# A lookup-and-MLP kernel: table loads moved to SyncE's queue, six places for kept units, and four of nine small tables summed on TensorE

## The chip, the cores and the metric

The kernel runs on one core of a Trainium2 chip. The metric is the device time of one execution in microseconds, as a median over runs; one further execution was profiled, and the rows below come from that one. TensorE (PE in the profile, its weight loads PEld), VectorE (DVE), ScalarE (ACT), GpSimd (POOL) and SyncE (SP) each work through their own list of instructions in order and meet at semaphores.

## What is computed

39 embedding tables of 64 columns are looked up for 2048 rows. Only the sum over the 64 columns of each looked-up row is used. All 741 products of pairs of the 39 sums, with 16 dense columns, go through three matrix products.

```python
e = jnp.stack([tbl_0[ids[:, 0]], ..., tbl_38[ids[:, 38]]], axis=1)   # (2048, 39, 64)
s = jnp.sum(e, axis=-1)
z = s[:, _ROW] * s[:, _COL]                                          # 741 pairs
h = jnp.concatenate([z, dense_ctx], axis=1)
h = jnp.maximum(h @ W_top1 + b_top1, 0.0)
h = jnp.maximum(h @ W_top2 + b_top2, 0.0)
y = h @ W_top3
```

## The kernel before

Since only the sum of each table row counts, the 29 tables of 1000 or 1250 rows are summed whole and then looked up by matrix products. They are packed three or four to a **unit**, nine units q = 0 to 8. A unit is 128 partitions x 32 rows x 64 columns, 1 MB, loaded as one `piece` (six places, `PIECE_SLOTS`). The list `STREAM` says in which order the units are loaded. The ten larger tables are gathered by GpSimd with indirect DMAs (L465), later partly replaced by streaming five of them in `strips` (L451, L557, L817).

**Summing.** VectorE sums half a unit in one reduction (L523); `ON_VECTOR` gives the turn at which each half is done. Units 4 and 7 are summed by ScalarE, one row of 64 at a time (L809), spread over the turns that `ON_SCALAR` names. VectorE then makes the unit's `table` (L536, L538, L546, functions `split_sums` and `place`).

**Looking up.** The batch is cut into four parts of 512. A **turn** n handles one unit and one part; there are 36, four to a unit, except that the last two units give one turn each first (n = 28, 29) and the other six at the end. For a turn:

- TensorE: `select_inputs` (L939, for the turn two ahead), which ScalarE makes into `onehot` (L774), then `select` (L948, two matmuls), which leaves for each id 32 candidates, one per low digit of the id.
- VectorE: `keep` (L586) leaves in `kept` the candidate whose low digit is the right one. It compares with `low_spread`, the low digits copied over the partitions, and needs that unit's `low_spread` to have landed.
- TensorE: `collect` (L957) adds the kept candidates up; the four of a unit are done together, after the `select` of the next unit's second turn.

VectorE's order around a new unit is fixed: the last `keep` but one of unit q, then `split_sums(q+1)` and `place(q+1)`, then the last `keep`. TensorE's first `select` of unit q+1 waits for that table. `kept` has five places (`KEPT_RING`): `keep` of turn n waits until turn n-5 is collected.

**The start.** The low digits come from `ids_T` (L406), are cut out by VectorE (L508), written to DRAM as `low_dram` (L413) and read back nine times, each spread over 96 or 128 partitions (`low_spread`, L417). ScalarE issues the loads of the first six pieces in one go (L902), as soon as the ids have landed; SyncE issues the last three (L402) after all nine `low_spread`.

**After the lookups** come eight steps of pair products, transposes and the matrix products (L992, L1016, L1153), with gathers and streamed strips beside them; nothing in them depends on the summing of the units except through the time at which the lookups end.

Of the kernel before, what the change touches and what calls it, by code (L numbers as in the profile page):

```python
# [31 lines left out]
P = 128  # L32
# [6 lines left out]
D = 64  # L39
# [24 lines left out]
ON_SCALAR = {4: (5, 9), 7: (15, 11)}  # L64
ON_VECTOR = {0: (1, 0), 1: (1, 1), 4: (2, 0), 5: (2, 1), 8: (3, 0), 9: (3, 1), 16: (5, 0), 17: (5, 1),
             20: (6, 0), 21: (6, 1), 24: (8, 0), 25: (8, 1)}
STREAM = (0, 1, 2, 4, 3, 7, 5, 6, 8)
ROW_TURNS = {26: (0, 0), 27: (0, 1)}
A_RING = 2
HOT_RING = 3  # L70
SEL_RING = 3
KEPT_RING = 5
LANES = 32
# [78 lines left out]
def build(nc, ids, ids_T, dense, tables, small_rows, stream_rows, coef, const, w1, w2, b2, w3, rows_of_2, out):  # L152
# [8 lines left out]
    with ExitStack() as ctx:  # L161
# [24 lines left out]
        blocks = const_sb[:, 0:4 * NQ].rearrange("p (q j) -> p q j", j=4)  # L186
        fold = const_sb[:, 4 * NQ:4 * NQ + LANES]


# [34 lines left out]

        b2_w3_rows = sb("b2_w3_rows", [P, 2, N2])

# [58 lines left out]
        coef_made = sem("coef_made")  # L285
        piece_summed, row_summed = sem("piece_summed"), sem("row_summed")
        strip_summed, strip_row_summed = sem("strip_summed"), sem("strip_row_summed")
# [23 lines left out]
        def summed_by_vector(n):  # L311

            return 2 * sum(q not in ON_SCALAR for q in STREAM[:n + 1])

        def summed_by_scalar(n):
            return SMALL_LOW * sum(q in ON_SCALAR for q in STREAM[:n + 1])


# [63 lines left out]
        def _(sp):  # L382
            def wait_summed(n):

                if STREAM[n] in ON_SCALAR:
# [14 lines left out]
            def load_piece(n):  # L400
                wait_summed(n - PIECE_SLOTS)
                sp.dma_start(piece[:, n % PIECE_SLOTS, :], small_rows[STREAM[n]]).then_inc(  # L402
                    piece_in[n % PIECE_SLOTS], 16)
# [6 lines left out]
            sp.dma_start(high_ids, ids_T[LOOK:NG, :].rearrange("f (c b) -> (f c) b", b=QB)).then_inc(  # L410
                high_ids_in, 16)
            sp.wait_ge(low_digits_made, 1)
            sp.dma_start(low_dram.rearrange("f (c b) -> (f c) b", b=QB), low_digits).then_inc(  # L413
                low_written, 16)
            sp.wait_ge(low_written, 16)
            for q in range(NQ):
                sp.dma_start(low_spread[0:unit_rows(q), q, :],  # L417
                             low_dram[START[q]:START[q] + WIDTH[q], :].unsqueeze(0).broadcast_to(
                                 (SMALL_LOW, WIDTH[q], T * P))).then_inc(low_in[q], 16)
            sp.wait_ge(high_digits_made, 2)  # L420
            sp.dma_start(high_dram.rearrange("f (c b) -> (f c) b", b=QB), high_digits[:, :]).then_inc(
                high_written, 16)
            for n in range(PIECE_SLOTS, NQ):
                load_piece(n)
            w1_chunks = w1.rearrange("(k p) n -> p k n", p=P)
# [8 lines left out]
            sp.dma_start(w3_sb[:, :], w3).then_inc(small_in, 16)  # L434
            sp.dma_start(b2_w3_rows[:, :, :], rows_of_2).then_inc(small_in, 16)
            sp.wait_ge(high_written, 16)
# [16 lines left out]
            sp.wait_ge(y_made, STEPS - 1 + TT)
            sp.dma_start(out.rearrange("(p t) o -> p (t o)", t=T), y[:, :]).then_inc(y_out, 16)
# [30 lines left out]
        def _(dve):  # L485
# [42 lines left out]
            def split_sums(q):  # L528

                if q in ON_SCALAR:  # L530
# [5 lines left out]
                nc.vector.tensor_copy(sum_parts[:, q % 2, 0, :], sums[:, q, :]).then_inc(sums_split, 1)  # L536
                dve.wait_ge(sums_split, 2 * q + 1)
                nc.vector.tensor_tensor(sum_parts[:, q % 2, 1, :], sums[:, q, :],  # L538
                                        sum_parts[:, q % 2, 0, :].bitcast(f32),
                                        ALU.subtract).then_inc(sums_split, 1)  # L540
# [128 lines left out]
            def step(g):  # L669
# [15 lines left out]
                if late:  # L685
# [11 lines left out]
                    for t in range(TT):  # L697
                        last_h1_low(t)
                        if t > 0:
                            dve.wait_ge(small_in, 48)  # L700
                            last_y(t - 1)
# [66 lines left out]
        def _(act):  # L768
# [159 lines left out]
            for h in range(1, AHEAD):  # L928
                place_looked(h, back_rest[:, :, h, :], 0, NG, F, 2)
            act.wait_ge(small_in, 48)  # L930
            for g in range(STEPS - 1):
# [3 lines left out]
        def _(pe):  # L935
# [6 lines left out]
            def select(n, bank_):  # L942
# [231 lines left out]
            for n, (q, h) in enumerate(turns):  # L1174
# [75 lines left out]
def constants():  # L1250
# [7 lines left out]
    windows = np.zeros((P, 3, 2 * (LANES + 2)), np.float32)  # L1258
    own = np.zeros((P, 3), np.float32)
    for n, width in enumerate((3, 4, 1)):  # L1260
        windows[row, n, ONE_AT + row % width] = 1
        own[:, n] = row // width
    return np.concatenate([blocks.reshape(P, -1), fold, windows.reshape(P, -1), own], axis=1)

# [44 lines left out]
```

## Time and profile before

| | us |
|---|---|
| median of 3 runs (240.12 to 252.12) | 240.76 |
| the profiled execution | 242.58 |
| its span, first to last instruction | 240.8 |
| busy TensorE / VectorE / ScalarE / GpSimd | 184.5 / 143.6 / 112.7 / 125.3 |
| mean granted clock of TensorE | 0.894 |

The span is the part of the time that the trace resolves; 1.8 us lie around it. A busy share is an average over stages that have different limits, so it has to be read stage by stage. The clock figure is a share of full speed: 1.00 is 2.4 GHz, 0.50 is 1.2 GHz.

### The profile page before, as it was taken

To read this page: it belongs to the slowest core of one execution; us is meant where nothing else is said; L and a number is where in the kernel's file an instruction comes from. 1 tells how busy PE (TensorE), PEld (TensorE's weight loads), DVE (VectorE), ACT (ScalarE), POOL (GpSimd) and SP (SyncE) were. 2 spreads that over 40 slices of the span, in tenths; PEclk is the share of its full clock that TensorE was granted. 3 is DMA by queue.
4 is the path that set the end of the run, shared out by engine and by line. 5 is a ranking of instruction groups with operands and counts; after the bars stand their busy time and mean duration, and the time that the engine had idled before them with its cause. 6 is when DMAs were issued, how large, how long until landed. Compare 5 with 4: busy or idle time off the path is not lost.

```text
span 240.8 us, 3442 instructions
## 1 busy us (share of the span) xinstructions
PE 184.5 (77%) x1160; PEld 146.2 (61%) x1160; DVE 143.6 (60%) x222; ACT 112.7 (47%) x512; POOL 125.3 (52%) x136
## 2 busy tenths in 40 slices
PE   0536049877769957979818688989798999999993
PEld 0413024333432335979708578779787889999883
DVE  2152086979995757979717749819834813515415
ACT  0284025989753507637771755477343231422320
POOL 3777777770007777477777773774770672000000
PEclk9955555899985989999995979999999999999999
DMA  4899999363089424837926994510110010000000
GB/s 117 277 402 398 277 317 351 120 205 115 6 221 370 146 78 127 276 101 263 396 52 208 270 395 156 158 30 16 22 30 5 14 27 16 3 0 0 3 0 1
DMA packets 12604, 35.93 MB, mean 149 GB/s; under 512 B 3245, under 2 KB 4639, under 8 KB 11436
## 3 DMA queue, kind: packets, MB, share of 16 engines
q1 hardware_dynamic: 7628, 25.23, 31.2%
q0 software_dynamic: 4096, 4.20, 7.9%
q10 hardware_dynamic: 864, 6.29, 6.9%
q8 instruction: 9, 0.15, 0.3%
q14 instruction: 7, 0.06, 0.1%
HBM read 35.63 MB, written 0.08 MB: 148 GB/s over the span
## 4 chain that ended last, share of the span: by engine, by line
PE 49%; DVE 20%; DMA 18%; ACT 6%; issue 5%; SPq 0%; DVEq 0%; ACTq 0%
PE h_ps L1016 19%; PE looked_ps L957 6%; DMA low_dram<-kept 6%; DMA piece<-in_stream 6%; DVE strip_sums L557 5%; PE h_ps L948 4%; DMA low_spread<-low_dram 4%; ACT piece L817 4%; PE h_ps L1049 3%; PE zt_ps L992 3%; PE sel_ps L948 3%; DVE kept L586 3%; DMA kept<-in_ids_T 2%; DVE z L623 2%; DVE sums L523 2%
## 5 line engine op out<-in xcount | busy, mean ns | idle before, releaser
L465 POOL DMA_INDIRECT rows<-in_tbl,ids_sb x128 | 124.5, 973 | 74.5 <-issue 37.2
L1016 PE MATMUL h_ps<-zt_hi,w_hi 128*128 128x256 f32 x168 | 48.0, 286 | 1.3 <-DVE zt_lo L631 1.3
L1016 PE MATMUL h_ps<-zt_lo,w_hi 128*128 128x256 f32 x168 | 47.5, 283 | 0.0
L1016 PE MATMUL h_ps<-zt_hi,w_lo 128*128 128x256 f32 x168 | 47.5, 283 | 0.0
L1016 PEld LDWEIGHTS h_ps<-zt_hi,w_hi 128*128 128x128 f32 x168 | 32.3, 192 | 2.9 <-issue 2.4
L1016 PEld LDWEIGHTS h_ps<-zt_lo,w_hi 128*128 128x128 f32 x168 | 32.2, 192 | 0.5
L1016 PEld LDWEIGHTS h_ps<-zt_hi,w_lo 128*128 128x128 f32 x168 | 32.2, 192 | 0.0
L817 ACT ACTIVATE piece<-piece 128x64 f32<-128x64 f32 x120 | 28.8, 248 | 7.0 <-DMA piece<-in_stream 7.0
L557 DVE TENSOR_REDUCE strip_sums<-piece 128x25 f32<-128x1600 f32 (+1 forms) x15 | 26.6, 1788 | 0.0
L774 ACT ACTIVATE onehot<-a_ps 128x512 fp32r<-128x512 f32 x26 | 15.3, 589 | 19.9 <-PE a_ps L939 19.8
L646 DVE SCALAR_TENSOR_TENSOR h_lo<-h_ps,h_hi 128x512 fp32r<-128x512 f32 x14 | 9.6, 687 | 24.9 <-ACT h_hi L839 24.9
L948 PE MATMUL h_ps<-onehot,table 128*96 128x512 f32 (+1 forms) x48 | 18.9, 483 | 6.6 <-DVE table L546 6.6
L817 ACT ACTIVATION_READ_ACCUMULATOR piece<-piece 128x1 f32 x120 | 23.3, 194 | 0.0
L586 DVE SCALAR_TENSOR_TENSOR kept<-low_spread,const_sb,h_ps 96x512 f32<-96x512 uint8 (+1 forms) x24 | 17.6, 738 | 6.3 <-PE looked_ps L957 4.4
L939 PE MATMUL a_ps<-featT,coef_sb 69*128 69x512 f32 x26 | 13.5, 519 | 10.2 <-ACT onehot L774 7.2
L1016 PE MATMUL h_ps<-h_hi,w_hi 128*128 128x256 f32 x52 | 17.1, 328 | 5.2 <-DVE h_lo L646 5.2
L827 ACT ACTIVATE zt_hi<-zt_ps 128x512 fp32r<-128x512 f32 x20 | 11.3, 595 | 20.7 <-PE zt_ps L992 20.7
L523 DVE TENSOR_REDUCE sums<-piece 128x16 f32<-128x1024 f32 x14 | 16.8, 1208 | 6.7 <-DMA piece<-in_small 6.7
L839 ACT ACTIVATE h_hi<-h_ps 128x512 fp32r<-128x512 f32 x14 | 8.3, 594 | 26.4 <-PE h_ps L1016 26.4
L948 PE MATMUL sel_ps<-onehot,table 128*96 128x512 f32 (+1 forms) x24 | 9.6, 488 | 13.9 <-DVE kept L586 10.1
L992 PE MATMUL zt_ps<-ident,z 128*128 128x128 f32 x80 | 12.7, 301 | 9.0 <-DVE z L623 3.4
L939 PEld LDWEIGHTS a_ps<-featT,coef_sb 69*128 69x128 f32 x26 | 5.6, 216 | 20.9 <-ACT onehot L774 12.7
(120 smaller groups left out, 349.2 us busy)
## 6 DMA issues: line engine op xcount, KB each, us to landing
piece<-in_stream SPq DMA_DIRECT2D x10, 800.0 KB, 6.6
piece<-in_stream SPq DMA_DIRECT2D x10, 768.0 KB, 6.8
piece<-in_small ACTq DMA_DIRECT2D x6, 1024.0 KB, 14.3
piece<-in_small SPq DMA_DIRECT2D x3, 1024.0 KB, 12.2
rows<-in_tbl,ids_sb POOLq DMA_INDIRECT x128, 2.5
piece<-in_w SPq DMA_DIRECT2D x2, 768.0 KB, 6.2
low_spread<-low_dram SPq DMA_DIRECT2D x6, 192.0 KB, 9.6
low_spread<-low_dram SPq DMA_DIRECT2D x3, 256.0 KB, 9.6
```

Of the source, the lines that this page charges most:

```text
L465: nc.gpsimd.indirect_dma_start(out=rows[:, slot, t, f * D:(f + 1) * D], out_offset=None, in_=tables[f], in_offset=bass.IndirectOffsetOnAxi ...
L523: nc.vector.tensor_reduce(sums[:, q, now], piece[:, n % PIECE_SLOTS, :].rearrange("p (r d) -> p r d", d=D)[:, now, :], axis=AX.X, op=ALU.a ...
L557: nc.vector.tensor_reduce(strip_sums[:, i, first:last], piece[:, slot, 0:(last - first) * D].rearrange("p (r d) -> p r d", d=D), axis=AX.X ...
L586: nc.vector.scalar_tensor_tensor(out=kept[0:count, n % KEPT_RING, :], in0=spread, scalar=const_sb[0:count, own:own + 1], in1=bank_[0:count ...
L774: nc.scalar.activation(onehot[:, n % HOT_RING, :], bank_[:, :], ACT.Relu).then_inc(onehot_made, 1)
L817: nc.scalar.activation(there, there, ACT.Copy, accum_out=strip_sums[:, i, first + row:first + row + 1]).then_inc(strip_row_summed, 1)
L827: nc.scalar.activation(zt_hi[:, 2 * c * NB:2 * (c + 1) * NB], zt_banks[banks, c][:, :], ACT.Copy).then_inc(zt_hi_made, 1)
L939: nc.tensor.matmul(bank_[:, :], coef_sb[0:KF, u, :], featT[0:KF, h * QB:(h + 1) * QB], start=True, stop=True).then_inc(a_done, 1)
L948: last = nc.tensor.matmul(bank_[0:count, :], part, onehot[:, n % HOT_RING, :], start=(half == 0), stop=(half == 1))
L957: nc.tensor.matmul(looked_ps[group * LANES:(group + 1) * LANES, :], const_sb[0:count, start:start + LANES], kept[0:count, n % KEPT_RING, : ...
L992: last = nc.tensor.transpose(zt_banks[banks, c][:, (k * TT + t) * P:(k * TT + t + 1) * P], z[:, parity, t, (2 * c + k) * P:(2 * c + k + 1) ...
L1016: last = nc.tensor.matmul(out_ap, lhs[a][:, k, m * P:(m + 1) * P], rhs[b][:, k * NB:(k + 1) * NB], start=(k == 0 and (a, b) == terms[0]), ...
```

## The change

1. SyncE issues all nine pieces, in turn with the `low_spread` copies: piece 0 ahead of the wait for the low digits, piece 1 behind the `low_dram` write, and from q = 1 on one piece behind each `low_spread`. ScalarE issues none. The write of `high_dram` moves behind all of these.
2. Units 1, 3, 5 and 8 (`ON_TENSOR`) are summed by TensorE. The host lays them out with two rows x 64 columns on the partitions; 16 matmuls, each with 128x128 of the piece as weights and two columns of ones (`pair_ones`), leave the 32 sums in a bank of PSUM. They are done in two halves of eight (`sum_on_tensor`), behind the `select` of the first and second turn of the unit before. VectorE sums only units 0, 2 and 6 now; unit 6 at turns 19 and 20.
3. `STREAM` has unit 5 ahead of unit 7. `kept` has six places. For its room `b2_w3_rows` is laid over the place of `low_spread[:, 0]` and loaded at the end.

```diff
-ON_VECTOR = {0: (1, 0), 1: (1, 1), 4: (2, 0), 5: (2, 1), 8: (3, 0), 9: (3, 1), 16: (5, 0), 17: (5, 1),
-             20: (6, 0), 21: (6, 1), 24: (8, 0), 25: (8, 1)}
-STREAM = (0, 1, 2, 4, 3, 7, 5, 6, 8)
+ON_VECTOR = {4: (2, 0), 5: (2, 1), 19: (6, 0), 20: (6, 1)}
+ON_TENSOR = (1, 3, 5, 8)
+STREAM = (0, 1, 2, 4, 3, 5, 7, 6, 8)
-KEPT_RING = 5
+KEPT_RING = 6
...
+            load_piece(0)
             sp.wait_ge(low_digits_made, 1)
             sp.dma_start(low_dram.rearrange("f (c b) -> (f c) b", b=QB), low_digits).then_inc(
                 low_written, 16)
+            load_piece(1)
             sp.wait_ge(low_written, 16)
             for q in range(NQ):
                 sp.dma_start(low_spread[0:unit_rows(q), q, :], ...).then_inc(low_in[q], 16)
+                if 1 <= q and q + 1 < NQ:
+                    load_piece(q + 1)
...
-            for n in range(PIECE_SLOTS, NQ):
-                load_piece(n)
...
-            act.wait_ge(low_ids_in, 16)
-            for n in range(PIECE_SLOTS):
-                act.dma_start(piece[:, n, :], small_rows[STREAM[n]]).then_inc(piece_in[n], 16)
...
+            def sum_on_tensor(q, half):
+                n = piece_of(q)
+                if half == 0:
+                    pe.wait_ge(piece_in[n % PIECE_SLOTS], 16 * (n // PIECE_SLOTS + 1))
+                    if summed_by_tensor(q) > 2:
+                        pe.wait_ge(sums_split, 2 * ON_TENSOR[summed_by_tensor(q) - 3] + 2)
+                for c in range(half * SMALL_LOW // 4, (half + 1) * SMALL_LOW // 4):
+                    last = nc.tensor.matmul(sums_of(q)[:, 2 * c:2 * c + 2],
+                                            piece[:, n % PIECE_SLOTS, c * P:(c + 1) * P], pair_ones,
+                                            start=True, stop=True)
+                if half == 1:
+                    last.then_inc(tensor_summed, 1)
...
                 select(n, sel_banks[n % SEL_RING])
+                for of in ON_TENSOR:
+                    first = min(first_turn(of), FIRST_DONE - 1)
+                    if n in (first - 4, first - 3):
+                        if n == 0:
+                            pe.wait_ge(featT_made, 1)
+                            pe.wait_ge(const_in, 16)
+                        sum_on_tensor(of, n - first + 4)
```

On SyncE, at the start of the program, before the change (`low_ids` is shown by the room it lies in, `kept`):

```order
L410 DMA looked_T<-in_ids_T 20x512
L413 DMA low_dram<-kept 116x512
L417 DMA low_spread<-low_dram 96x1x2048 x5
L417 DMA low_spread<-low_dram 128x1x2048 x3
L417 DMA low_spread<-low_dram 96x1x2048
L421 DMA high_dram<-high_digits 20x512
L402 DMA piece<-in_small 128x2048 x3
```

and after it:

```order
L428 DMA looked_T<-in_ids_T 20x512
L420 DMA piece<-in_small 128x2048
L433 DMA low_dram<-kept 116x512
L420 DMA piece<-in_small 128x2048
L438 DMA low_spread<-low_dram 96x1x2048 x2
L420 DMA piece<-in_small 128x2048
L438 DMA low_spread<-low_dram 96x1x2048
L420 DMA piece<-in_small 128x2048
```

The pieces now stand in one line with the digits, where six of them had been on ScalarE's queue.

On TensorE, from the last `select` of unit 1 to the third of unit 2 (turns 7 to 10), before:

```order
L948 MATMUL h1_ps0<-onehot,table 96x512 x2
L939 MATMUL a_ps<-featT,coef_sb 128x512
L948 MATMUL h1_ps1<-onehot,table 96x512 x2
L939 MATMUL h2_ps<-featT,coef_sb 128x512
L948 MATMUL sel_ps<-onehot,table 96x512 x2
L957 MATMUL looked_ps<-kept,const_sb 32x512 x4
L939 MATMUL a_ps<-featT,coef_sb 128x512
L948 MATMUL h1_ps0<-onehot,table 96x512 x2
```

and after:

```order
L968 MATMUL h1_ps0<-onehot,table 96x512 x2
L959 MATMUL a_ps<-featT,coef_sb 128x512
L968 MATMUL h1_ps1<-onehot,table 96x512 x2
L980 MATMUL zt_ps0<-const_sb,piece 128x2 x8
L959 MATMUL h2_ps<-featT,coef_sb 128x512
L968 MATMUL sel_ps<-onehot,table 96x512 x2
L980 MATMUL zt_ps0<-const_sb,piece 128x2 x8
L991 MATMUL looked_ps<-kept,const_sb 32x512 x4
L959 MATMUL a_ps<-featT,coef_sb 128x512
L968 MATMUL h1_ps0<-onehot,table 96x512 x2
```

Sixteen matmuls stand between the unit's first `select` and its third; the same is found at turns 0 and 1, 16 and 17, 24 and 25.

On VectorE, around the making of unit 5's table (turns 16 to 20), before:

```order
L586 SCALAR_TENSOR_TENSOR kept<-low_spread,const_sb,sel_ps 96x512
L523 TENSOR_REDUCE sums<-piece 128x16
L586 SCALAR_TENSOR_TENSOR kept<-low_spread,const_sb,h1_ps0 96x512
L523 TENSOR_REDUCE sums<-piece 128x16
L586 SCALAR_TENSOR_TENSOR kept<-low_spread,const_sb,h1_ps1 96x512
L586 SCALAR_TENSOR_TENSOR kept<-low_spread,const_sb,sel_ps 96x512
L536 CAST sum_parts<-sums 128x32
L538 TENSOR_TENSOR sum_parts<-sums,sum_parts 128x32
L546 TENSOR_TENSOR table<-sum_parts,const_sb 128x256
L586 SCALAR_TENSOR_TENSOR kept<-low_spread,const_sb,h1_ps0 96x512
L523 TENSOR_REDUCE sums<-piece 128x16
```

and after:

```order
L610 SCALAR_TENSOR_TENSOR kept<-low_spread,const_sb,h1_ps0 96x512
L610 SCALAR_TENSOR_TENSOR kept<-low_spread,const_sb,h1_ps1 96x512
L610 SCALAR_TENSOR_TENSOR kept<-low_spread,const_sb,sel_ps 96x512
L545 TENSOR_REDUCE sums<-piece 128x16
L560 CAST sum_parts<-zt_ps0 128x32
L562 TENSOR_TENSOR sum_parts<-zt_ps0,sum_parts 128x32
L570 TENSOR_TENSOR table<-sum_parts,const_sb 128x256
L610 SCALAR_TENSOR_TENSOR kept<-low_spread,const_sb,h1_ps0 96x512
L545 TENSOR_REDUCE sums<-piece 128x16
```

The two reductions of unit 5 are gone, and one of unit 6 has moved to stand directly ahead of the making of unit 5's table.

## Rows read from the trace of the kernel before

**Rows 1.** Engines by stretch (us:us, busy in it, granted clock, DMA share, GB/s).

```profile
13.00:43.70 30.70, 15.82 (x37) 7.95 (x37) 15.72 (x26) 12.78 (x52) 23.08 (x26) 0.50 1.01 344
43.70:71.00 27.30, 20.59 (x99) 10.31 (x98) 25.58 (x43) 23.08 (x117) 8.06 (x9) 1.00 0.42 119
71.00:77.80 6.80, 5.82 (x16) 2.26 (x16) 4.17 (x9) 1.66 (x4) 4.23 (x5) 0.50 0.97 348
```

**Rows 2.** Chain of what ended last, its start (start us, us, what).

```profile
7.03 14.67 DMA low_dram<-kept
21.72 9.46 DMA low_spread<-low_dram
```

**Rows 3.** DMA queues from 7 to 21 us (packets, MB, share of 16 engines).

```profile
q10 hardware_dynamic: 621, 4.59, 85.5%
...
q1 hardware_dynamic: 200, 0.25, 5.4%
```

**Rows 4.** DMA issues up to 5.5 us (KB each, us to landing).

```profile
ids_sb<-in_ids SPq DMA_DIRECT2D x1, 312.0 KB, 3.3
...
const_sb<-in_const SPq DMA_DIRECT2D x1, 137.5 KB, 8.6
```

**Rows 5.** TensorE's timeline, first selects of units 0, 2, 4, 5, 7, 8 [idle before].

```profile
17.79 1.17 PE L948 MATMUL sel_ps<-onehot,table 128*96 128x512 f32 x2 [1.08 <-DVE table L546]
...
42.89 1.05 PE L948 MATMUL h_ps<-onehot,table 128*96 128x512 f32 x2
...
53.79 0.67 PE L948 MATMUL h_ps<-onehot,table 128*96 128x512 f32 x2 [0.81 <-DVE table L546]
...
59.45 0.70 PE L948 MATMUL h_ps<-onehot,table 128*128 128x512 f32 x2 [1.48 <-DVE table L546]
...
71.50 1.19 PE L948 MATMUL h_ps<-onehot,table 128*128 128x512 f32 x2 [2.16 <-DVE table L546]
...
73.59 1.14 PE L948 MATMUL h_ps<-onehot,table 128*96 128x512 f32 x2 [0.48 <-DVE table L546]
```

**Rows 6.** The chain at the 1.2 GHz clock, unit 1 (start us, us, what).

```profile
35.29 1.14 PE h_ps L948 x2
36.43 0.43 PE h_ps L939
```

**Rows 7.** The chain at the 2.4 GHz clock, unit 3 up to unit 4's table.

```profile
48.80 0.68 PE sel_ps L948 x2
49.48 0.23 PE h_ps L939
49.71 0.46 PE h_ps L948 x2
50.16 0.99 PE looked_ps L957 x8
51.16 0.43 PE a_ps L939
51.59 0.47 PE h_ps L948 x2
...
53.27 0.38 DVE table L546
```

**Rows 8.** VectorE's timeline: sum of unit 0, then turns 17 to 19.

```profile
14.48 2.35 DVE L523 TENSOR_REDUCE sums<-piece 128x16 f32<-128x1024 f32 x2 [6.72 <-DMA piece<-in_small]
...
56.01 1.21 DVE L523 TENSOR_REDUCE sums<-piece 128x16 f32<-128x1024 f32 x1
57.14 0.73 DVE L586 SCALAR_TENSOR_TENSOR kept<-low_spread,const_sb,h_ps 96x512 f32<-96x512 uint8 x1
57.80 0.73 DVE L586 SCALAR_TENSOR_TENSOR kept<-low_spread,const_sb,sel_ps 96x512 f32<-96x512 uint8 x1
```

**Rows 9.** Float32 matmuls of one column with 128x128 weights: the chain, then their line.

```profile
109.72 0.94 PE h_ps L1153 x8
...
L1153 PEld LDWEIGHTS h_ps<-w_sb,h x56: 186/192/192, 109.6 to 235.0; 128*128 128x128 f32 x56
```

**Rows 10.** Weight loads of L948, min/median/max ns.

```profile
L948 PEld LDWEIGHTS h_ps<-onehot,table x48: 159/190/333, 18.8 to 85.0; 128*96 128x96 f32 x32, 128*128 128x128 f32 x16
```

**Rows 11.** The chain behind unit 8's first select, at the 1.2 GHz clock.

```profile
74.73 1.87 PE looked_ps L957 x8
76.60 0.73 PE a_ps L939
77.32 0.76 PE sel_ps L948 x2
```

More of the change, by code:

```diff
@@ L187, in build @@
         fold = const_sb[:, 4 * NQ:4 * NQ + LANES]
+        PAIR_ONES = 4 * NQ + LANES + 3 * 2 * (LANES + 2) + 3
+        pair_ones = const_sb[:, PAIR_ONES:PAIR_ONES + 2]
         WINDOW, OWN = {}, {}
@@ L223, in build @@
         w3_sb = sb("w3_sb", [P, M2])
-        b2_w3_rows = sb("b2_w3_rows", [P, 2, N2])
+        b2_w3_rows = low_spread[:, 0, 0:2 * N2 * 4].bitcast(f32).rearrange("p (a n) -> p a n", n=N2)
         h1_rows = kept[:, 0:TT, :]
@@ L279, in build @@
         dense_in, w2_in, small_in, y_out = sem("dense_in"), sem("w2_in"), sem("small_in"), sem("y_out")
+        rows_of_2_in = sem("rows_of_2_in")
         gathered_last = sem("gathered_last")
@@ L285, in build @@
         coef_made = sem("coef_made")
-        piece_summed, row_summed = sem("piece_summed"), sem("row_summed")
+        piece_summed, row_summed, tensor_summed = sem("piece_summed"), sem("row_summed"), sem("tensor_summed")
         strip_summed, strip_row_summed = sem("strip_summed"), sem("strip_row_summed")
@@ L311, in summed_by_vector, with summed_by_tensor, sums_of @@
         def summed_by_vector(n):
-            return 2 * sum(q not in ON_SCALAR for q in STREAM[:n + 1])
+            return 2 * sum(q not in ON_SCALAR and q not in ON_TENSOR for q in STREAM[:n + 1])
         def summed_by_scalar(n):
             return SMALL_LOW * sum(q in ON_SCALAR for q in STREAM[:n + 1])
+        def summed_by_tensor(q):
+            return ON_TENSOR.index(q) + 1
+        def sums_of(q):
+            if q in ON_TENSOR:
+                first = (ON_TENSOR.index(q) % 2) * SMALL_LOW
+                return zt_ps[0][:, first:first + SMALL_LOW]
+            return sums[:, q, :]
         LAST = NQ - 2
@@ L383, in wait_summed @@
             def wait_summed(n):
-                if STREAM[n] in ON_SCALAR:
+                if STREAM[n] in ON_TENSOR:
+                    sp.wait_ge(tensor_summed, summed_by_tensor(STREAM[n]))
+                elif STREAM[n] in ON_SCALAR:
                     sp.wait_ge(row_summed, summed_by_scalar(n))
@@ L400, in load_piece @@
             def load_piece(n):
-                wait_summed(n - PIECE_SLOTS)
+                if n >= PIECE_SLOTS:
+                    wait_summed(n - PIECE_SLOTS)
                 sp.dma_start(piece[:, n % PIECE_SLOTS, :], small_rows[STREAM[n]]).then_inc(
@@ L434, in _ @@
             sp.dma_start(w3_sb[:, :], w3).then_inc(small_in, 16)
-            sp.dma_start(b2_w3_rows[:, :, :], rows_of_2).then_inc(small_in, 16)
             sp.wait_ge(high_written, 16)
@@ L452, in _ @@
                     piece_in[slot], 16)
+            sp.wait_ge(kept_made, len(turns))
+            sp.dma_start(b2_w3_rows, rows_of_2).then_inc(rows_of_2_in, 16)
             sp.wait_ge(y_made, STEPS - 1 + TT)
@@ L528, in split_sums @@
             def split_sums(q):
-                if q in ON_SCALAR:
+                if q in ON_TENSOR:
+                    dve.wait_ge(tensor_summed, summed_by_tensor(q))
+                elif q in ON_SCALAR:
                     dve.wait_ge(row_summed, summed_by_scalar(piece_of(q)))
@@ L535, in split_sums @@
                     dve.wait_ge(table_made, q - 1)
-                nc.vector.tensor_copy(sum_parts[:, q % 2, 0, :], sums[:, q, :]).then_inc(sums_split, 1)
+                nc.vector.tensor_copy(sum_parts[:, q % 2, 0, :], sums_of(q)).then_inc(sums_split, 1)
                 dve.wait_ge(sums_split, 2 * q + 1)
-                nc.vector.tensor_tensor(sum_parts[:, q % 2, 1, :], sums[:, q, :],
+                nc.vector.tensor_tensor(sum_parts[:, q % 2, 1, :], sums_of(q),
                                         sum_parts[:, q % 2, 0, :].bitcast(f32),
@@ L699, in step @@
                         if t > 0:
-                            dve.wait_ge(small_in, 48)
+                            dve.wait_ge(rows_of_2_in, 16)
                             last_y(t - 1)
@@ L929, in _ @@
                 place_looked(h, back_rest[:, :, h, :], 0, NG, F, 2)
-            act.wait_ge(small_in, 48)
+            act.wait_ge(small_in, 32)
             for g in range(STEPS - 1):
@@ L1259, in constants @@
     own = np.zeros((P, 3), np.float32)
+    pairs = np.repeat(np.eye(2, dtype=np.float32), D, axis=0)
     for n, width in enumerate((3, 4, 1)):
@@ L1262, in constants @@
         own[:, n] = row // width
-    return np.concatenate([blocks.reshape(P, -1), fold, windows.reshape(P, -1), own], axis=1)
+    return np.concatenate([blocks.reshape(P, -1), fold, windows.reshape(P, -1), own,
+                           pairs], axis=1)
 def kernel(**inputs):
@@ L1287 @@
             small[q, base:].reshape(-1)[:flat.size] = flat
+        if q in ON_TENSOR:
+            small[q] = small[q].reshape(P, SMALL_LOW // 2, 2, D).transpose(2, 3, 1, 0).reshape(P, -1)
     stream = np.zeros((X, P, STREAM_ROWS * D), np.float32)
```

## The prediction, made before the changed kernel had run

> **What bounds the kernel now.** I read three views: the chain of what ended last, for where time goes at the start; the engines by stretch, for busy time and clock; and TensorE's timeline at each unit's first select, for what one unit costs. At the start the chain hangs on two DMAs: the low digits take 14.67 us to be written, the first spread copy another 9.46 us, and so the first keep starts at 31.2 us [rows 2]. Unit 0's sums were ready long before (VectorE finished them at 16.8, first select at 17.79) [rows 5, 8]. The digits are only a little data, and from 7 to 21 us ScalarE's queue q10 takes 85.5% of the DMA engines while SyncE's q1 gets 5.4% [rows 3]. The six pieces delay the digits.
>
> From there each unit is a cycle: first select, next first select. At 2.4 GHz unit 3's cycle runs from 48.80 to 53.79, 5.0 us, with no reduction on VectorE. On the chain it is TensorE 3.3 us (two selects, L939 twice, the collects, a third select), then keep, 0.66 us, and splitting and placing with their gaps, 1.1 us, before TensorE goes on [rows 5, 7]. TensorE idles only 0.81 us of it. Where VectorE also sums a unit, cycles are 5.7 to 5.9 (53.79 to 59.45; 42.89 to 48.80), since VectorE is full: four keeps of 0.66, two reductions of 1.13 (56.01 to 57.14), and the table [rows 5, 7, 8]. At 1.2 GHz unit 1 takes 7.6 (35.29 to 42.89), all TensorE [rows 5, 6]. So one VectorE sum costs only 0.7 to 0.9 us per unit at the full clock, and nothing at the half.
>
> **Part 1, the loads.** The constants, issued at 1.9, land 8.6 us later at 10.5 [rows 4]; piece 0 now stands behind them in the same queue. 1 MB at the some 400 KB/us that the engines moved in this stretch (the 4.59 MB of q10 in 14 us at 85.5%) takes 2.7 us; landing near 13.6, a little before 14.48 [rows 3, 8]. Unit 0's table then is 3.3 us later (14.48 to 17.79), so first select at 17.0 [rows 5, 8]. The digit write: at least 3.3 us like the ids, at most the 14.67 of before [rows 2, 4]; behind piece 0, I take a landing at 14.8. The spread: between 3.3 and 9.46 us; I take 6, since piece 1 stands ahead: 20.8. First keep at about 21 instead of 31.2, 10 us earlier. Later pieces come at 1.2 MB per unit with the spread copy, about 3.5 us, less than any cycle below, so none is waited for. SyncE waits in its row for pieces 6 to 8 until a place is summed, with spread copies 6 to 8 and the MLP weights behind; those are needed 20 turns later, and that costs nothing. ScalarE loses the issuing, off the path.
>
> **Part 2, the sums on TensorE.** Nearest row: L1153, also float32, also 128x128 weights, one column instead of two. The program has four such matmuls a step, the trace eight in 0.94 us, so each float32 matmul is two loads and two passes and takes 0.235 us [rows 9]. A half of eight is 1.87 us, a unit 3.7 us, at 2.4 GHz. At 1.2 GHz a weight load takes 333 instead of 190 ns, 1.75 times as long [rows 10]; between that (3.3 a half) and a doubling (3.7) I take 3.5. Bounds for a unit: 1.9 us if one load per matmul were enough at 2.4 GHz, 7.4 if all of it doubled.
> The Trainium skill ("TensorE: Matmul & The Clock Gate", LDWEIGHTS) lets a load of 128 columns take 128/1.2 ns, 107 ns. An estimate by it for 32 loads is 3.4 us a unit; the row, with 117 ns, is close.
> They stand between first and third select, and the third select is what the last keep before the next table waits for. So they lengthen the cycle by all of it, and save at most the 0.9 us of VectorE: TensorE's share of the cycle is 3.3 + 3.7 = 7.0, plus 1.8 of keep and table, 8.8.
>
> Cycle by cycle. **Start:** first select 17.0, at 1.2 GHz (the clock is at half from 13.0) [rows 1]: select 1.0, sum 3.5, L939 and select 1.3, sum 3.5, L939 and select 1.1: 27.4. Keep of turn 2 and the table 1.8 more: unit 1's first select at 29.2, against 35.29: 6.1 earlier [rows 6]. The digits' 10 us are only partly used; unit 1's sum is in their place. **Clock:** before, it rose at 43.7, 8.4 us after unit 1's first select and 11.7 after TensorE took up work at 32.0 [rows 1, 6]. Now TensorE is busy without a break from 17.0, so I let it rise at about 27, if sums count as work for it. **Unit 1:** at 2.4 GHz with VectorE's two reductions of unit 2: 5.9, 35.1. **Unit 2** with unit 3's sums: 8.8, 43.9. **Unit 3:** 5.0, 48.9. **Unit 4:** unit 5's sums, and unit 6's first reduction now stands on the path ahead of unit 5's table: 5.0 + 3.7 + 1.1 = 9.8, 58.7. **Unit 5:** 5.2, 63.9. **Unit 6** with unit 8's sums: 8.8, 72.7. Before, unit 7's first select was at 71.50 [rows 5]. The lead of 6.1 is gone: 1.2 behind. The cross-check is TensorE's busy time from 43.7 to 71: 20.6 of 27.3 us; three summed units add 11, more than the 6.7 us it idles [rows 1].
>
> **Behind that.** Before, TensorE had idled 2.16 us ahead of 71.50, and the clock was at half from 71.0 to 77.8 [rows 1, 5]. Unit 8's first select at 73.59 to the next at 77.32 took 3.7 us, of which 1.87 collects and 0.73 L939 [rows 5, 11]. At the full clock the same work is 0.68, 0.99 and 0.43, 1.6 us less, and the select behind it 0.3 less (0.76 against 0.47) [rows 7, 11]. Now TensorE idles 0.9 there, so I take the 1.9. Net 0.7 faster.
>
> **Part 3.** Six places for kept: the keep of a unit's second turn no longer waits for the collects, but the chain goes through the third select, which stands behind the collects on TensorE anyway; nothing at the full clock. The order of pieces 5 and 7 and the late load of two rows: nothing, as both have 20 us or more of room. If that cover were gone, a 1 MB load would cost its 2.7 us. The eight steps behind are moved as a whole.
>
> Sum: 242.6 us of the profiled execution (1.8 of it around the span) less 0.7 is 241.9. That execution is 1.8 above the median of the runs, so on the median's scale 240.76 - 0.7 = **240.1 us**, no change.
>
> **Rivals.**
> A. *Slower: the clock falls during the sums.* At 71.0 the clock fell after 2.16 us of idling in which the stretch before still had 1.7 us of matmuls; the sums stream only two columns a load, and no row shows whether that keeps the clock. If it does not, the start and unit 1 stay at half (29.2 + 7.6 = 36.8), and in units 2, 4 and 6 the clock falls some 3 us in: the rest of TensorE's 7.0 doubles, 12.6, 13.7, 12.6; units 3 and 5 then run mostly at half, 7.2 and 7.4. Unit 7 starts at 36.8 + 53.5 = 90.3, 18.8 late: 259.6 us. It turns slower by over 2% when two of the three fall. Against it: in the steps L1153 does not pull the clock down, but there full matmuls stand on either side.
> The Trainium skill's same page ("HAM oscillation — how this bites in real kernels") tells of a kernel whose short bursts of matmuls were parted by waits and whose clock fell at every tile. By that rule this rival is the likelier; the trace bears it out only for the wait before 71.0.
> B. *Only the long wait of unit 4 drops the clock.* TensorE idles 0.9 + 1.1 = 2.0 us there, nearly the 2.16. Unit 5 then takes 7.6, not 5.2: 242.5, still no change.
> C. *Faster: a sum is half as dear,* one load and pass each. Units 2, 4, 6 save 1.9 each, the start 3 more until the spread copy bounds it: 8.7 us off, 231.4.
> D. *The loads do not do what they should.* If write and spread take their 24.1 us also in one queue, the first keep is at 31 and at least 5 of the lead is lost: 245.
>
> **How the numbers follow.** Two per cent, 4.8 us, is about what can be told. Forecast with B 0.44, A 0.33, C 0.17, D 0.06. Range: from 234, where C begins, up to 260, just over A; the forecast's own range is 237 to 243. Faster: C and a little of the forecast's edge, 0.2. Same: 0.42. Slower: A, half of D, an edge of B, 0.38.
>
> **What would show it.** First keep at 20 to 22 us; L980 with 16 records of about 117 ns per half; unit 2's cycle at 8.8 with TensorE idle under 1 us; unit 4's a us longer than unit 2's; the clock at 1.00 from about 27 us to the end of the lookups. A clock at 0.50 inside units 2, 4, 6 is A. Records of L980 that are eight per half are C. What would make all of it wrong is if VectorE, not TensorE's third select, ended the cycles.

## The result and the profile after

The change made the kernel slower: 263.0 us in the median of 4 runs (261.92 to 267.67), against 243.5 for the kernel before in the same session. The ratio is 1.092, with a 95% interval of 1.085 to 1.100. The forecast was no change. Some executions of any kernel take some per cent longer than its fastest; the ratios, here and below, leave out those more than 1.5% above it, so a ratio need not be that of the medians. The profiled execution took 263.35 us, its span 261.5 us, 20.7 more than before's 240.8.

Here is the page of the changed kernel: the span, busy time by engine (us, share, instructions), TensorE and its granted clock in 40 slices, and the shares of the chain that ended last.

```profile
span 261.5 us, 3693 instructions
...
PE 219.3 (84%) x1288; PEld 177.2 (68%) x1288; DVE 135.4 (52%) x214; ACT 113.1 (43%) x512; POOL 126.1 (48%) x136
...
PE   1439999989899969579895396988978999999994
...
PEclk9999999996555599899999777999999999999999
...
PE 62%; DVE 16%; DMA 10%; ACT 6%; issue 4%; SPq 1%; DVEq 0%; ACTq 0%
```

TensorE's busy time went from 184.5 to 219.3 us. Four summed units were to add four times 3.7, or 15; it is 35. The page lists the sums themselves (L980, with its weight loads) and the lookups, so the next thing to read is how long one of each takes. The same operations by line, with min/median/max ns and the first and last start:

```profile
L980 PEld LDWEIGHTS zt_ps<-const_sb,piece x128: 187/333/337, 19.5 to 88.3; 128*128 128x128 f32 x128
L980 PE MATMUL zt_ps<-const_sb,piece x128: 167/352/354, 19.9 to 88.4; 128*128 128x2 f32 x128
```

The median weight load takes 333 ns. That is the value which a load had before at the half clock, while 190 was the one at the full clock [rows 10]. So most of the 128 sums ran at 1.2 GHz. The stretches between the points at which the durations change say where (us:us, length, busy time and records of each engine, clock, DMA share, GB/s):

```profile
20.20:54.50 34.30, 34.06 (x117) 24.16 (x118) 12.86 (x24) 14.27 (x76) 25.94 (x28) 1.00 0.84 285
54.50:61.30 6.80, 6.00 (x37) 3.82 (x36) 4.25 (x8) 4.77 (x26) 0.00 (x0) 0.99 0.72 257
61.30:92.10 30.80, 29.47 (x103) 20.00 (x102) 10.85 (x18) 10.95 (x53) 0.00 (x0) 0.50 0.34 111
92.10:109.10 17.00, 11.82 (x49) 4.58 (x47) 13.55 (x24) 7.46 (x16) 11.12 (x11) 1.00 0.25 70
```

The clock column of the first row must not be believed. This execution's clock record shows nothing before 54.5, and there the view prints 1.00. The durations say otherwise, as TensorE's timeline shows (start us, us, what, and in brackets the idle time before):

```profile
28.45 1.05 PE L968 MATMUL h_ps<-onehot,table 128*96 128x512 f32 x2
...
38.98 1.14 PE L968 MATMUL h_ps<-onehot,table 128*96 128x512 f32 x2 [0.19 <-DVE table L570]
39.91 3.40 PE L980 MATMUL zt_ps<-const_sb,piece 128*128 128x2 f32 x16
43.75 1.05 PE L968 MATMUL sel_ps<-onehot,table 128*96 128x512 f32 x2
...
54.48 0.63 PE L968 MATMUL h_ps<-onehot,table 128*96 128x512 f32 x2
...
59.23 1.84 PE L980 MATMUL zt_ps<-const_sb,piece 128*128 128x2 f32 x16
61.30 1.05 PE L968 MATMUL h_ps<-onehot,table 128*96 128x512 f32 x2
62.16 3.41 PE L980 MATMUL zt_ps<-const_sb,piece 128*128 128x2 f32 x16
...
71.95 1.19 PE L968 MATMUL h_ps<-onehot,table 128*128 128x512 f32 x2 [1.23 <-DVE table L570]
...
93.93 0.71 PE L968 MATMUL h_ps<-onehot,table 128*128 128x512 f32 x2 [0.88 <-DVE table L570]
```

A pair of selects takes 1.05 us until 54.48, and 0.63 from there. So TensorE stood at half clock from the start to 54.5, rose, and fell again at 61.3, in the sums for unit 5: the first half of eight matmuls takes 1.84, the second 3.41. Between 20.2 and 54.5 it was occupied for 34.06 of 34.30 us. It idled hardly at all, and still was not given the full clock. Before, it rose at 43.7 [rows 1].

One thing here is not explained by the sums. From 28.0 to 40.1 there is none of them: TensorE did lookups alone, with 0.2 us of idling, and stayed at half clock for these 12 us. From 65.5 to 80.7 it was the same, with 1.3 us of idling. Before, lookups had the full clock 8.4 us after unit 1's first select.

The chain in unit 2's cycle, where the forecast had 8.8 us (start us, us, what):

```profile
38.98 1.14 PE h_ps L968 x2
40.12 3.20 PE zt_ps L980 x16
43.32 0.64 PE h_ps L959
43.95 0.85 PE sel_ps L968 x2
44.81 3.20 PE zt_ps L980 x16
48.01 1.87 PE looked_ps L991 x8
49.88 0.73 PE a_ps L959
50.61 0.85 PE h_ps L968 x2
...
53.21 1.14 PE sel_ps L968 x2
```

It is TensorE from end to end, 14.2 us, of which the sums are 6.4. Compare [rows 7]: the collects take 1.87 instead of 0.99. The half clock nearly doubles not only the sums but what stands between them.

And the start: the chain up to unit 0's first select, then VectorE's first keep.

```profile
2.71 12.91 DMA piece<-in_small
...
15.65 2.36 DVE sums L545 x2
...
18.96 1.17 PE sel_ps L968 x2
20.12 3.21 PE zt_ps L980 x16
```

```profile
20.25 0.74 DVE L610 SCALAR_TENSOR_TENSOR kept<-low_spread,const_sb,sel_ps 96x512 f32<-96x512 uint8 x1 [0.27 <-PE sel_ps L968]
```

The loads did what they should: the first keep starts at 20.25 and waits for its select, no longer for the digits [rows 2]. But the 11 us are not used. The sums for unit 1 now stand on TensorE instead, and unit 1's first select is at 31.23, only 4.1 earlier than before [rows 6].

### The profile page after: what moved, and what is told of

Its sections match the earlier page's. It is cut to its first block, busy times and chain, and to the rows that moved or that the text cites. A ratio compares the mean times of both kernels' runs of the same rounds, so it can differ in the third digit from the quotient of the medians.

```text
span 261.5 us, 3693 instructions
## 1 busy us (share of the span) xinstructions
PE 219.3 (84%) x1288; PEld 177.2 (68%) x1288; DVE 135.4 (52%) x214; ACT 113.1 (43%) x512; POOL 126.1 (48%) x136
## 4 chain that ended last, share of the span: by engine, by line
PE 62%; DVE 16%; DMA 10%; ACT 6%; issue 4%; SPq 1%; DVEq 0%; ACTq 0%
PE h_ps L1050 18%; PE zt_ps L980 9%; PE looked_ps L991 7%; PE h_ps L968 6%; DMA piece<-in_stream 5%; DMA piece<-in_small 5%; DVE strip_sums L581 5%; PE sel_ps L968 4%; ACT piece L841 3%; PE h_ps L1083 3%; PE a_ps L959 3%; PE zt_ps L1026 3%; PE h_ps L959 2%; DVE z L647 2%; PE h_ps L1187 2%
## 5 line engine op out<-in xcount | busy, mean ns | idle before, releaser
L487 POOL DMA_INDIRECT rows<-in_tbl,ids_sb x128 | 125.3, 979 | 94.5 <-DVE s L616 54.5
L610 DVE SCALAR_TENSOR_TENSOR kept<-low_spread,const_sb,h_ps 96x512 f32<-96x512 uint8 (+1 forms) x24 | 17.8, 742 | 32.0 <-PE h_ps L968 32.0
L980 PEld LDWEIGHTS zt_ps<-const_sb,piece 128*128 128x128 f32 x128 | 27.4, 315 | 1.8 <-issue 0.3
L980 PE MATMUL zt_ps<-const_sb,piece 128*128 128x2 f32 x128 | 25.7, 331 | 0.0
L968 PE MATMUL h_ps<-onehot,table 128*96 128x512 f32 (+1 forms) x48 | 21.9, 551 | 4.3 <-DVE table L570 4.2
L959 PE MATMUL a_ps<-featT,coef_sb 69*128 69x512 f32 x26 | 15.5, 595 | 9.2 <-ACT onehot L798 6.6
L959 PEld LDWEIGHTS a_ps<-featT,coef_sb 69*128 69x128 f32 x26 | 6.5, 249 | 22.5 <-issue 10.0
## 6 DMA issues: line engine op xcount, KB each, us to landing
piece<-in_small SPq DMA_DIRECT2D x9, 1024.0 KB, 13.2
```

What stands on the lines that cost most here:

```text
L487: nc.gpsimd.indirect_dma_start(out=rows[:, slot, t, f * D:(f + 1) * D], out_offset=None, in_=tables[f], in_offset=bass.IndirectOffsetOnAxi ...
L610: nc.vector.scalar_tensor_tensor(out=kept[0:count, n % KEPT_RING, :], in0=spread, scalar=const_sb[0:count, own:own + 1], in1=bank_[0:count ...
L959: nc.tensor.matmul(bank_[:, :], coef_sb[0:KF, u, :], featT[0:KF, h * QB:(h + 1) * QB], start=True, stop=True).then_inc(a_done, 1)
L980: last = nc.tensor.matmul(sums_of(q)[:, 2 * c:2 * c + 2], piece[:, n % PIECE_SLOTS, c * P:(c + 1) * P], pair_ones, start=True, stop=True)
```

## The experiments

Three questions: which of the two parts costs the time; whether the sums cost it by their own length or through the clock; and whether the first part alone is worth something. Kernels of one session share the runs of the kernel before: 243.9 us in the median of 7 for the first four, 243.6 of 17 for the next three, 245.6 of 11 for the last two.

### Each part alone

**paced_only** keeps the loads and the six places, and lets VectorE sum as before:

```diff
-ON_VECTOR = {4: (2, 0), 5: (2, 1), 19: (6, 0), 20: (6, 1)}
-ON_TENSOR = (1, 3, 5, 8)
+ON_VECTOR = {0: (1, 0), 1: (1, 1), 4: (2, 0), 5: (2, 1), 8: (3, 0), 9: (3, 1), 16: (5, 0), 17: (5, 1),
+             20: (6, 0), 21: (6, 1), 24: (8, 0), 25: (8, 1)}
+ON_TENSOR = ()
```

> The changed kernel's loads and six places, but all units summed as before (VectorE and ScalarE). Theory 1, the loads bring what their part of the forecast said: first keep at 20 to 21 us, unit 1's first select at about 25.7 (before 35.3), cycles behind it as before, so 9 to 10 us off: 231, ratio 0.96. Rival, paced pieces arrive late and VectorE waits for units 2, 3 and 5: a wait for in_small of over 1 us at more than one reduction, 236 or more.

Measured: 237.76 us (235.77 to 242.0), ratio 0.981 with 0.961 to 1.000, so a gain of up to 4%, or nearly none. Unit 1's first select is at 25.19, so here the early digits are used, 10 us of them. Unit 7's is at 63.87. Some of the 10 is lost on the way, and ScalarE's and TensorE's timelines show one place:

```profile
28.68 0.26 ACT L834 ACTIVATE piece<-piece 128x64 f32<-128x64 f32 x1 [4.81 <-DMA piece<-in_small]
```

```profile
30.03 0.50 PE L960 MATMUL a_ps<-featT,coef_sb 69*128 69x512 f32 x1 [2.48 <-ACT onehot L799]
```

ScalarE waits 4.81 us for unit 4's piece, whose sums are queued ahead of the next `onehot`, and TensorE then waits 2.48 for that. The clock falls to half with it, as the stretches show:

```profile
23.80:30.60 6.80, 3.32 (x17) 1.36 (x16) 5.40 (x9) 1.99 (x14) 5.26 (x6) 0.99 1.02 346
30.60:37.50 6.90, 6.76 (x20) 2.50 (x18) 5.67 (x9) 6.80 (x43) 5.09 (x6) 0.51 1.03 357
37.50:51.10 13.60, 10.50 (x52) 5.52 (x49) 10.97 (x22) 12.43 (x69) 10.25 (x12) 1.00 1.03 361
```

The DMA share is at 1.02 there: the pieces come no faster than the engines carry them, beside the gathers.

**sums_only** keeps the sums on TensorE and takes the loads and places of the kernel before:

```diff
-KEPT_RING = 6
+KEPT_RING = 5
...
+            act.wait_ge(low_ids_in, 16)
+            for n in range(PIECE_SLOTS):
+                act.dma_start(piece[:, n, :], small_rows[STREAM[n]]).then_inc(piece_in[n], 16)
```

> Four units summed on TensorE, but loads as before (ScalarE issues six) and five places. Theory 1, the sums also keep the clock at 1.2 GHz: units 2 to 6 take the 14, 5.5, 13, 8 and 14 us of the changed kernel, 265 us or more. Theory 2, the sums cost only their own 3.4 us a unit at 2.4 GHz and the half clock has another cause (the earlier start): the clock is at 1.00 from about 44 us on, 247 to 249 us.

Measured: 265.79 us (263.0 to 266.04), ratio 1.092 with 1.077 to 1.108. So the sums carry the whole loss. The ratio is that of the whole change, 1.092: what the loads give back beside the sums is too small to be told. This kernel's clock record begins early. It has the half clock from 12.9 to 64.1 without a break, through a unit 3 without sums, and then the full clock for only 3.4 us, as unit 5's sums begin:

```profile
12.90:64.10 51.20, 44.05 (x140) 28.44 (x141) 19.96 (x37) 22.38 (x105) 31.17 (x34) 0.50 0.75 251
64.10:67.50 3.40, 3.40 (x29) 3.19 (x27) 0.74 (x1) 1.67 (x12) 0.00 (x0) 0.99 0.00 0
```

### The sums with more columns

**wide_sums** is the changed kernel in which each sum matmul streams the two columns of ones 64 times over, 128 columns instead of 2. Order, weight loads and number of instructions are the same. The 126 extra results are written into the PSUM columns behind and never used. A half then takes 1.78 us at the full clock instead of 1.68, so if length were the matter, this kernel could only be slower.

```diff
-                    last = nc.tensor.matmul(sums_of(q)[:, 2 * c:2 * c + 2],
-                                            piece[:, n % PIECE_SLOTS, c * P:(c + 1) * P], pair_ones,
+                    last = nc.tensor.matmul(zt_ps[0][:, at + 2 * c:at + 2 * c + P].rearrange("p (r j) -> p r j", j=2),
+                                            piece[:, n % PIECE_SLOTS, c * P:(c + 1) * P],
+                                            pair_ones.unsqueeze(1).broadcast_to((P, P // 2, 2)),
```

> The changed kernel with 128 columns streamed in each of the sums' matmuls instead of two (the pair of ones read 64 times; the extra results are written and never used). Weight loads, order and waits stay. Theory 1, the clock is low because two streamed columns do not count as work: now it rises by about 30 us and stays, summed units take 8.4 us instead of 14, 240 to 245 us. Theory 2, the clock follows weight loads or the waits between: it stays as in the changed kernel, 263 us, or more if the wider matmul is itself longer than the weight load.

Measured: 245.59 us (243.59 to 249.74), ratio 1.013 with 0.993 to 1.032. More work on the busiest engine gave back 17.4 of the 19.5 us. L980 in this kernel, and its stretches:

```profile
L980 PEld LDWEIGHTS zt_ps<-const_sb,piece x128: 187/190/337, 19.4 to 71.2; 128*128 128x128 f32 x128
L980 PE MATMUL zt_ps<-const_sb,piece x128: 270/273/422, 19.8 to 71.3; 128*128 128x128 f32 x128
```

```profile
24.50:58.70 34.20, 28.93 (x172) 19.24 (x171) 20.54 (x38) 23.17 (x129) 22.51 (x24) 1.00 0.95 322
58.70:68.90 10.20, 10.10 (x36) 6.43 (x35) 4.83 (x9) 4.46 (x22) 0.00 (x0) 0.51 0.31 104
```

In a stretch as long as the changed kernel's first, TensorE is occupied for less (28.93 us against 34.06), gets 172 records done instead of 117, and has the full clock. Part of that difference in occupied time is an effect of the clock, since at the half one the same work takes longer. But the two kernels differ only in the columns that each sum streams and writes, so it is this that decides between the half clock and the full one here. It is not shown why lookups alone, which stream 512 columns at a time, stayed at half clock for 12 us in the changed kernel. The chain in unit 2:

```profile
34.38 0.68 PE h_ps L968 x2
35.07 1.78 PE zt_ps L980 x16
36.85 0.23 PE h_ps L959
37.08 0.46 PE sel_ps L968 x2
37.55 1.78 PE zt_ps L980 x16
39.33 0.99 PE looked_ps L992 x8
...
42.46 0.37 DVE table L570
...
42.96 0.67 PE sel_ps L968 x2
```

A cycle of 8.6 us: this is the forecast's cycle, with its wait for VectorE's table at the end. The clock falls once, at 58.7, behind this wait ahead of unit 5:

```profile
57.71 0.70 PE L968 MATMUL h_ps<-onehot,table 128*128 128x512 f32 x2 [2.00 <-DVE table L570]
```

That is what rival B said, so the next kernel takes the reduction out of this wait. **wide_moved** is wide_sums with unit 6's reductions a turn later, where they do not stand ahead of unit 5's table:

```diff
-ON_VECTOR = {4: (2, 0), 5: (2, 1), 19: (6, 0), 20: (6, 1)}
+ON_VECTOR = {4: (2, 0), 5: (2, 1), 20: (6, 0), 21: (6, 1)}
```

> As wide_sums, but unit 6's two reductions at turns 20 and 21 instead of 19 and 20. In wide_sums TensorE idled 2.0 us ahead of unit 5's table and the clock was at half from 58.7 to 68.9. Theory (the forecast's rival B), that wait of 2.0 us takes the clock down: without it TensorE idles 0.9 us, the clock stays at 1.00 to the end of unit 6, and unit 7's first select comes 5 us or more earlier than 75.3; 239 to 241 us. Rival, only the reduction's own 1.1 us goes: 244 us and the clock still falls near 59.

Measured: 241.10 us (238.74 to 245.46, 11 runs), ratio 0.995 with 0.990 to 0.999. The wait is 0.87 and the clock stays up through the lookups. The profiled execution took 245.5 us, but it lost its time behind them: 171.2 us from unit 8's first select on, against 164.4 in wide_sums.

```profile
56.12 0.70 PE L968 MATMUL h_ps<-onehot,table 128*128 128x512 f32 x2 [0.87 <-DVE table L570]
```

```profile
23.00:70.40 47.40, 40.70 (x244) 27.16 (x242) 28.60 (x53) 30.72 (x158) 23.68 (x25) 1.00 0.88 293
```

The traces do not give a length of wait from which the clock falls. It fell to half with a wait of 1.47 us ahead of 50.82 in paced_only, and not with one of 1.48 ahead of 59.45 before [rows 5], nor with one of 1.99 ahead of 31.12 in paced_fill (below).

The cycles of all these, as differences of first selects in us (of before, the forecast and rival A, and three traces):

| | before | forecast | rival A | after | wide_sums | wide_moved |
|---|---|---|---|---|---|---|
| unit 0 starts | 17.8 | 17.0 | 17.0 | 19.0 | 18.9 | 18.9 |
| unit 0 | 17.5 | 12.2 | 12.2 | 12.3 | 9.9 | 9.1 |
| unit 1 | 7.6 | 5.9 | 7.6 | 7.8 | 5.6 | 5.6 |
| unit 2 (sums) | 5.9 | 8.8 | 12.6 | 14.2 | 8.6 | 8.6 |
| unit 3 | 5.0 | 5.0 | 7.2 | 5.5 | 5.0 | 5.3 |
| unit 4 (sums) | 5.7 | 9.8 | 13.7 | 13.2 | 9.8 | 8.6 |
| unit 5 | 5.7 | 5.2 | 7.4 | 7.7 | 7.1 | 5.7 |
| unit 6 (sums) | 6.4 | 8.8 | 12.6 | 14.3 | 10.6 | 8.7 |
| unit 7 starts | 71.5 | 72.7 | 90.3 | 93.9 | 75.3 | 70.4 |

### The first part, and what can be had with it

**paced_five** is paced_only with `KEPT_RING = 5`, for what the sixth place is worth.

> As paced_only, but five places for kept units. Forecast's step: the sixth place is worth nothing at the full clock, the same time as paced_only within 1 us. Rival: with VectorE full in five of the cycles, the keep that no longer waits for the collects is worth 0.5 us or so a unit, paced_five 2 to 4 us slower than paced_only.

Measured: 239.41 us (236.44 to 240.74), ratio 0.983 with 0.968 to 0.998, beside paced_only's 0.981 with 0.961 to 1.000. No difference can be told.

Two kernels go at ScalarE's wait for unit 4's piece. **paced_late_rows** starts unit 4's sums two turns later, and **paced_swap** loads unit 4 ahead of unit 2, both from paced_only:

```diff
-ON_SCALAR = {4: (5, 9), 7: (15, 11)}
+ON_SCALAR = {4: (7, 8), 7: (15, 11)}
```

> As paced_only, but ScalarE sums unit 4 at turns 7 to 14 instead of 5 to 13. In paced_only ScalarE waited 4.8 us for that piece (it landed at 28.7), and TensorE idled 2.5 us with the clock at 0.50 behind it. Theory, that wait is what is left on the path of the paced loads: TensorE's idle time at 27.5 to 30 is under 0.5 us, unit 2's first select at 31 (33.0 in paced_only), and the clock does not fall there: 2 to 4 us less than paced_only, 234 or below. Rival, four rows a turn make ScalarE the bound at turns 7 to 14 and give it back: same as paced_only.

```diff
-ON_VECTOR = {0: (1, 0), 1: (1, 1), 4: (2, 0), 5: (2, 1), 8: (3, 0), 9: (3, 1), 16: (5, 0), 17: (5, 1),
+ON_VECTOR = {0: (1, 0), 1: (1, 1), 5: (2, 0), 6: (2, 1), 8: (3, 0), 9: (3, 1), 16: (5, 0), 17: (5, 1),
-STREAM = (0, 1, 2, 4, 3, 5, 7, 6, 8)
+STREAM = (0, 1, 4, 2, 3, 5, 7, 6, 8)
```

> As paced_only, but unit 4's piece is loaded ahead of unit 2's, and unit 2 is summed by VectorE one turn later (turns 5 and 6). Theory, ScalarE no longer waits but VectorE does, for a piece landing at 28.6: unit 2's table 1 us earlier than in paced_only at best, 1 us less in all. Rival, it is later than in paced_only, since a reduction of 1.1 us now stands behind the landing on the path: 1 to 2 us more.

Measured: paced_late_rows 235.73 us (230.64 to 239.56, 6 runs), ratio 0.959 with 0.945 to 0.973; paced_swap 238.47 us (236.8 to 239.23), ratio 0.987 with 0.979 to 0.995. In the traces ScalarE's wait is 2.01 in the first and 1.48 in the second. For the first this is not the work of the change alone: another execution of the same kernel (paced_late_again, below) has 4.07. There ScalarE came to the wait 1.0 us sooner, as the clock had risen at 22.4 and not at 28.4, and the piece landed 1.0 later. The expectation that the clock would then not fall missed too: it fell at 38.9 in the one and at 32.9 in the other. The interval of paced_late_rows overlaps paced_only's, so a gain over it is not shown. And paced_swap only moves the late piece: now TensorE waits 4.64 us for unit 2's table.

```profile
34.11 1.14 PE L969 MATMUL h_ps<-onehot,table 128*96 128x512 f32 x2 [4.64 <-DVE table L571]
```

Last, the lesson on the clock turned round. **paced_fill** is paced_late_rows with 29 matmuls more, of 512 columns, on TensorE behind the last select ahead of each of units 2 to 8, where it waits for a table. They write into a bank of PSUM that is free at that time, and their results are never used.

```diff
+IDLE_FILL = {2: 2, 3: 4, 4: 3, 5: 3, 6: 5, 7: 8, 8: 4}
...
+                for unit, count in IDLE_FILL.items():
+                    if n == first_turn(unit) - 1:
+                        for _ in range(count):
+                            nc.tensor.matmul(zt_ps[0][:, :], coef_sb[0:KF, q, :], featT[0:KF, 0:QB],
+                                             start=True, stop=True)
```

> As paced_late_rows, with unused float32r matmuls of 512 columns (2 to 8 of them, 0.23 us each at 2.4 GHz) put behind the last select of each unit from 1 on, where TensorE waits for the next table. Nothing else changes and their results are never read. Theory, the clock follows streamed work: with the waits filled it does not fall at 38.9 and 66.2 as in paced_late_rows, unit 4's first select comes 2 us earlier and the whole is 2 to 4 us shorter: 231 to 233 us. Rival, the fill stands in the way of the select_inputs behind it, and what the clock gives is lost: same or slower than paced_late_rows.

Beside it on the same chip ran paced_late_rows once more, as **paced_late_again**:

> paced_late_rows once more, on the same chip as paced_fill, so that the two can be compared: ratio 0.95 to 0.97 to the kernel before, paced_fill 1 to 2% below it.

Measured: paced_fill 230.47 us (228.61 to 236.22, 6 runs), ratio 0.949 with 0.939 to 0.960; paced_late_again 238.88 us (230.4 to 242.6, 6 runs), ratio 0.956 with 0.943 to 0.969. The medians are 8.4 us apart, the ratios by less than 0.01. By the ratios, paced_fill is faster than the kernel before by 4 to 6%, but its lead over paced_late_rows is not shown. What the trace does show is the clock, up through a stretch in which it fell at 30.6, 51.1 and 64.6 in paced_only and at 38.9 and 65.9 in paced_late_rows:

```profile
24.00:66.00 42.00, 35.90 (x166) 19.46 (x166) 36.72 (x63) 31.48 (x159) 25.65 (x27) 1.00 1.02 327
```

```profile
61.40 0.70 PE L970 MATMUL h_ps<-onehot,table 128*128 128x512 f32 x2 [0.32 <-DVE table L572]
```

The wait ahead of unit 7 that was 2.16 us before [rows 5] is 0.32, and no fall follows it. This is one execution. Of the 13.5 us by which its span is shorter than the one before, 10.1 lie ahead of unit 7's first select, part of them won by the loads, and the rest behind it, where little had been changed.

## Why the prediction was wrong, step by step

**The clock: the step that failed.** "Now TensorE is busy without a break from 17.0, so I let it rise at about 27, if sums count as work for it." With these sums it did not. TensorE was busy without a break, but the clock rose only at 54.5, and was at half again from 61.3 to 92.1. The wide sums show that the two columns are the cause and not something that came along with it: with the same order and more columns it rose by 24.5, and the time fell from 263.0 to 245.6 us (ratios 1.092 with 1.085 to 1.100, and 1.013 with 0.993 to 1.032). The condition "if sums count" was put, and the rival named, and then the likelier side was chosen from a row that could not tell. L1153 did not pull the clock down, but it runs for 0.94 us at a time with full matmuls around it [rows 9]. None of the rows put on record shows matmuls of few columns for as long as a half of the sums. The fall at 71.0 could not tell either: it stood behind a wait.

**Rival A** is what happened: 259.6 us forecast, 263.0 measured; unit 7 at 90.3, measured 93.9. Its cycles of units 0 and 1 are met within 0.2 us, from a start that came 2.0 later. It let the clock be up in the first 3 us of each summed unit, and units 2 and 6 had none of that: 14.2 and 14.3 instead of 12.6. Unit 3 got the clock back in its first turn and took 5.5, not 7.2. The Trainium skill ("TensorE: Matmul & The Clock Gate", "HAM oscillation — how this bites in real kernels") tells of short bursts of matmuls parted by waits, with the clock falling at each. The trace agrees in that the clock went up at 54.5 and down again at 61.3. But no waits did it here: the stretch from 20.2 to 54.5 has 0.24 us of idling. "Part 1" of that page of the Trainium skill has the gate go by how busy the engine has been. Read as time occupied, this does not agree with the pair of 34 us stretches: 34.06 us occupied went with the half clock, 28.93 with the full one.

**The price of a sum** was right in its form: 16 records a half, two for each float32 matmul, so rival C is out. In size it is 1.68 us a half at 2.4 GHz where 1.87 was forecast, and 3.20 at 1.2 GHz where 3.5 was. That is 105 ns a record against the 117 of L1153 [rows 9]. The Trainium skill's 107 ns for a load of 128 columns ("TensorE: Matmul & The Clock Gate", LDWEIGHTS), cited beside that row, agrees with the trace: 3.4 us a unit by it, 3.36 measured.

**The cycles** were right where the clock was. With it up, unit 2 takes 8.6 (forecast 8.8), unit 3 5.0 (5.0), unit 4 9.8 (9.8), in the table's column of wide_sums. The microsecond that unit 6's reduction puts ahead of unit 5's table was there, and so was **rival B**: the clock fell with the 2.00 us wait, and with the reduction moved it did not, and unit 7 came 4.9 us earlier (75.3 to 70.4). Of these 0.8 lay in unit 0, where nothing had been changed. In time, 245.6 and 241.1 us, the two are told apart less surely, since their intervals overlap (wide_sums from 0.993, wide_moved up to 0.999). That wide_moved, at a ratio of 0.995, comes out at the forecast's 0.997 is in part luck: its clock rose by 23 and not 27, it has one microsecond less in unit 4, and its unit 0 started 1.9 later.

**The loads.** First keep forecast at 21, measured 20.25; rival D is out. Unit 0's first select forecast at 17.0, measured 18.96, because piece 0 landed at 15.6 and not 13.6: the 2.7 us for 1 MB supposed that the DMA engines work for it alone once the constants are in, and piece 1 and the gathers were moved beside it. "None is waited for" held in the changed kernel for all pieces but the first, since at the half clock it was too slow to wait. At the full clock it does not hold: ScalarE waited 1.30 us for unit 4's piece in wide_sums and 4.81 in paced_only. The 3.5 us per unit took all of the engines' rate for pieces and spread copies, though the gathers run beside them.

**The end.** Unit 8's first select to the end of the span takes 165.5 us; before it was 167.2. The gain of 1.9 is 1.7. **Six places** for nothing: no run tells them from five.

## What to carry to other kernels

Work moved onto TensorE is priced twice, once by its length and once by what it does to the clock of everything around it. Sums of two columns per weight load filled the engine's time here and left it at the half clock, which cost some 17 us beside the same sums with 128 columns. Before trusting a row as evidence that an operation is harmless for the clock, look at what stands on either side of it.

When one part of a change frees time at a stage (the digits, 11 us) and another part puts work into the same stage (the sums for unit 1), time each part alone. The loads without the sums brought ratios of 0.981, 0.983 and 0.959 in three kernels, and the whole change hid that.

## What the runs showed of the hardware that was not expected

- Adding work to the busiest engine made the kernel faster. The kernel with 128 columns a pass was done 17.4 us sooner than the one with 2, and in paced_fill 29 unused matmuls cost nothing that the runs could tell.
- How long lookups take to bring the clock up varies, in one kernel from execution to execution: in two of paced_late_rows they began at 18.8 and 18.5, and the full clock came at 28.4 and 22.4. In the changed kernel 12 us of them, from 28.0, did not bring it.
- The time for which the engine is occupied said little about its clock. 34.06 of 34.30 us occupied went with 1.2 GHz, 28.93 of 34.20 with 2.4 GHz.
- The digits' write, issued at 7.56 behind piece 0 in the same queue, was done by 16.17, when SyncE issued the first spread copy: 8.6 us. Before it took 14.67 us on a queue that held little, beside one that held six pieces [rows 2, 3]. Here it was better to stand behind one large transfer than beside six.
